# Keys of the attention made ahead in three slots instead of two, and three weight sums moved to earlier mixer steps

## The diff under test

Keys take three slots: the object for tile t projects, copies and rotates tile t, casts tile t-1 (`turned`), and subtracts and transposes tile t-2 (`split`). RK has two buffers. DVE's key cast moves from behind the residual to behind the queries' cast. One more attention step (9) has a key object, for the low part and transpose of key 15. The first weight sum moves to the end of mixer step 2, the other two to the end of step 3.

```diff
-    RQ = sb("RQ", [P, D]); RK = sb("RK", [P, D])
+    RQ = sb("RQ", [P, D]); RK = [sb(f"RK{i}", [P, D]) for i in range(2)]
...
-            self.last = t - 1 if t > 0 else None
+            self.turned = t - 1 if 0 <= t - 1 < B else None
+            self.split = t - 2 if 0 <= t - 2 < B else None
...
-            rotate(pool, KS[:], kcos, ksin, self.t, rkA, rkB, RK, rk_prod, rk_done)
+            rotate(pool, KS[:], kcos, ksin, self.t, rkA, rkB, RK[self.t % 2], rk_prod, rk_done)
 
         def cast(self, dve):
-            t = self.last
+            t = self.turned
...
         def low(self, pool):
-            t = self.last
+            t = self.split
...
         def transpose(self, sp):
-            t = self.last
+            t = self.split
...
             queries(0)
+            if key is not None:
+                key.cast(dve)
             rowmax(1, 1)
             residual(4)
-            if key is not None:
-                key.cast(dve)
             rowmax(1, 2)
...
-            return attn["Key"](t, 5) if BESIDE <= s and t <= B else None
+            return attn["Key"](t, 5) if BESIDE <= s and t < B + 2 else None
...
-                    if s >= M_END - ffw["n_w"] and s < M_END:
-                        ffw["magnitudes"](act, s - M_END + ffw["n_w"])
+                    if s == 2:
+                        ffw["magnitudes"](act, 0)
+                    if s == 3:
+                        ffw["magnitudes"](act, 1)
+                        ffw["magnitudes"](act, 2)
```

More of the change, by code:

```diff
@@ L767, in cast @@
             ka = KA[t % 2][:].rearrange("p h (r d) -> p h r d", d=HD)
-            dve.tensor_copy(ka[:, :, 0:3:2], RK[:].rearrange("p (h d) -> p h d", d=HD).unsqueeze(2)
+            dve.tensor_copy(ka[:, :, 0:3:2], RK[t % 2][:].rearrange("p (h d) -> p h d", d=HD).unsqueeze(2)
                             .broadcast_to([P, H, 2, HD])).then_inc(k1_done, 1)
         def low(self, pool):
-            t = self.last
+            t = self.split
             if t is None:
@@ L776, in low @@
             pool.wait_ge(k1_done, t + 1)
-            nc.gpsimd.tensor_tensor(ka[:, :, HD:2 * HD], RK[:].rearrange("p (h d) -> p h d", d=HD),
+            nc.gpsimd.tensor_tensor(ka[:, :, HD:2 * HD], RK[t % 2][:].rearrange("p (h d) -> p h d", d=HD),
                                     ka[:, :, 0:HD], ALU.subtract).then_inc(k2_done, 1)
         def transpose(self, sp):
-            t = self.last
+            t = self.split
             if t is None:
```

## The program it belongs to

```python
x = layernorm(x + attn(x, Wi, Wf, Wg, Wo, g_norm_weight))      # gated recurrence, ternary weights
x = layernorm(x + xattn(x, ctx, pos, pos, Wq, Wkv, Wout, bout)) # cross attention, 32 heads of 8
x = layernorm(x + ffn(x, w_gate, w_up, w_down))                 # gated FFN, ternary weights

# in xattn
k, v = split(ctx @ Wkv); q, k = rope(q), rope(k)
w = softmax(q @ k.T / sqrt(8)); y = (w @ v) @ Wout + bout
# in ffn, for each of the three weights
scale = mean(abs(w)) + 1e-5; wq = clip(round(w / scale), -1, 1)
```

## Where the time went without the edit

| | us |
|---|---|
| median of three runs | 429.61 |
| lowest, highest run | 425.11, 430.48 |
| profiled execution | 427.01 |
| its span, first to last instruction | 425.3 |
| PE busy | 294.7 (69%) |
| DVE busy | 287.3 (68%) |
| ACT busy | 238.9 (56%) |
| POOL busy | 208.9 (49%) |

### One profiled run, no edit

One profiled execution on the slowest core, in us unless ns is written; L12 is line 12 of the kernel. 1 busy time (PEld: TensorE's weight loads), 2 busy tenths in 40 slices (PEclk: granted clock), 3 DMA queues, 4 the chain that ended last, 5 costly groups with the idle time before them and its releaser, 6 DMA issues.

```text
span 425.3 us, 9278 instructions
## 1 busy us (share of the span) xinstructions
PE 294.7 (69%) x3172; PEld 192.9 (45%) x3172; DVE 287.3 (68%) x627; ACT 238.9 (56%) x473; POOL 208.9 (49%) x489
## 2 busy tenths in 40 slices
PE   0353677876754676649459496999999847888972
PEld 0232455654543443435336253656666523455541
DVE  3878699998757755246244442888888346999982
ACT  4263467888522214325235233777767734899994
POOL 3322478666597536360642614455541202467674
PEclk9995689999775659577586655999999868999998
DMA  7980011121111212120211202121120000011011
GB/s 212 330 218 20 2 25 25 27 40 35 25 25 26 49 29 40 35 48 6 51 27 27 50 2 52 28 53 28 30 48 9 2 0 0 3 37 37 27 36 63
DMA packets 50744, 19.43 MB, mean 46 GB/s; under 512 B 42000, under 2 KB 49936, under 8 KB 50704
## 3 DMA queue, kind: packets, MB, share of 16 engines
q1 hardware_dynamic: 50704, 18.90, 18.8%
HBM read 8.27 MB, written 2.10 MB: 24 GB/s over the span
## 4 chain that ended last, share of the span: by engine, by line
PE 35%; DVE 16%; issue 9%; POOL 7%; ACT 6%; SPq 5%; DMA 3%; DVEq 1%; POOLq 0%; ACTq 0%
PE psum L1102 8%; PE psum L1061 5%; PE psum L1086 5%; DVE M L969 4%; PE psum L1135 3%; SPq L796 3%; DMA qt<-MT 3%; PE psum L1046 3%; PE psum L1403 2%; SPq L785 2%; PE psum L1115 2%; PE psum L379 2%; ACT region_k L1203 1%; PE psum L739 1%; DVE region_q L1378 1%
## 5 line engine op out<-in xcount | busy, mean ns | idle before, releaser
L904 ACT ACTIVATE region_a<-psum,exp_scale 128x1024 f32<-128x1024 f32 x64 | 71.3, 1115 | 67.9 <-PE psum L1086 67.8
L969 DVE TENSOR_REDUCE M<-psum 128x8 f32<-128x1024 f32 x64 | 78.2, 1222 | 22.5 <-PE psum L1061 22.2
L1086 PE MATMUL psum<-qt,KT 32*128 32x128 f16 x512 | 30.0, 246 | 36.9 <-DMA qt<-MT 35.2
L1102 PE MATMUL psum<-region_a,region_k 128*32 128x128 f32 x1024 | 46.4, 305 | 0.3 <-ACT region_a L904 0.3
L777 POOL TENSOR_TENSOR KA<-RK,KA 128x256 f16<-128x256 f32 x16 | 10.8, 676 | 60.9 <-DVE KA L768 60.8
L1086 PEld LDWEIGHTS psum<-qt,KT 32*128 32x128 f16 x512 | 18.3, 106 | 47.2 <-DMA qt<-MT 36.8
L1403 PE MATMUL psum<-FW,FXT 128*128 128x512 f16 x128 | 31.0, 386 | 7.3 <-DVE FXT L1383 5.4
L1061 PE MATMUL psum<-KT,qt 32*128 32x128 f16 x512 | 28.7, 238 | 9.7 <-DVE M L969 8.0
L1102 PEld LDWEIGHTS psum<-region_a,region_k 128*32 128x32 f32 x1024 | 26.7, 118 | 17.4 <-issue 13.4
L987 DVE RECIPROCAL rs<-psum 128x32 f32<-128x32 f32 x16 | 5.6, 353 | 37.3 <-PE psum L1115 37.3
L1061 PEld LDWEIGHTS psum<-KT,qt 32*128 32x128 f16 x512 | 16.3, 101 | 24.6 <-DVE M L969 13.6
(11 more groups left out here) (209 smaller groups left out, 805.9 us busy)
## 6 DMA issues: line engine op xcount, KB each, us to landing
X<-in_x_dram SPq DMA_DIRECT2D x4, 512.0 KB, 6.9
out_dram<-X SPq DMA_DIRECT2D x16, 128.0 KB, 1.7
region_k<-in_L_ffn_w_gate_dram SPq DMA_DIRECT2D x1, 1024.0 KB, 11.4
region_k<-in_L_ffn_w_up_dram SPq DMA_DIRECT2D x1, 1024.0 KB, 9.8
region_k<-in_L_ffn_w_down_dram SPq DMA_DIRECT2D x1, 1024.0 KB, 10.8
qt<-MT SPq DMA_DIRECT2D x64, 2.0 KB
region_w<-in_L_attn_Wi_dram SPq DMA_DIRECT2D x1, 256.0 KB, 3.6
region_w<-in_L_attn_Wf_dram SPq DMA_DIRECT2D x1, 256.0 KB, 3.5
```

Source lines behind the costliest of these rows:

```text
L904: act.activation(PB[c % 2], ps_P, ACT.Exp, scale=exp_scale[:, 0:1]).then_inc(exp_done, 1)
L969: dve.tensor_reduce(M[:, j:j + 2, n:n + 4], ps_L, AX.X, ALU.max).then_inc(max_done, 1)
L1086: ins = pe.matmul(ps_P[:, b, k], KT[rows, t, n + k], QT[t % NB][rows, n + k], start=True, stop=True, tile_position=(R * (j + b), 0))
L1102: ins = pe.matmul(ps_v[R * g:R * g + R, c], V[t % NV][:, h], PB[c % 2][:, g // 2, 2 * (g % 2) + e], start=(e == 0), stop=(e == 1), tile_po ...
```

## Timing with the edit

Change in run time: -10.6%.

| | before | after |
|---|---|---|
| median, us | 430.05 | 385.17 |
| lowest, highest run, us | 425.11, 431.16 | 380.35, 387.57 |
| profiled execution, us | 427.01 | 384.70 |
| its span, us | 425.3 | 382.9 |
| mean granted clock | 0.828 | 0.886 |

The median before now holds a fourth run. The ratio is 0.894 with a 95% interval of 0.882 to 0.906: faster, by about 45 us. The forecast was 382 us in a range of 376 to 396.

What follows compares the result with a forecast made beforehand. The prediction took waits to bound the kernel: PE waits for maxima held on SP behind a key's transpose, itself waiting for POOL and DVE's cast. 427.0 - 43.9 (attention) - 0.75 (weight sums) = 382.4, 382 us, range 376 to 396.

Steps and rivals of the forecast that it cites:

- The chain: Attention key steps: low part behind the cast, transpose behind it on SP, so maxima leave 6.2 us late.
- Low part and transpose one step later: Attention key steps: maxima leave 0.5 us late at most; 0.2 us carried per key step, ends 0 and 0.8.
- Steps 5 to 7: Attention: three key steps of 8.9 us each, from 182.3 to 209.0, at a clock of 1.00.
- Step 8: Attention, a key step without a projection: 8.3 us, ending at 217.3.
- Rival 1: Attention key steps: POOL too late, wait moves, PE's clock stays low, five steps of 13.3 us; 403 us, chance 0.10.
- Step 3: Attention, first with a stall: PE moves up 2.0 us, from 173.44 to 171.4; the stall stays at 4 us.
- The cast's move at nothing: DVE in key steps: moving the key's cast earlier costs nothing beyond the 0.2 us; without cover 2 us in all.
- The magnitudes: Three weight sums on ACT, moved earlier in the mixer: 0.75 us less net; ends 3.4 less and 1 more.
- step 4: Mixer: about 11 us with the sums. Attention: begins at the low clock, 10.85 us, ends 8.9 and 13.3.
- The sum: Whole kernel: 427.0 less 43.9 in attention and 0.75 for the weight sums gives 382.4 us.
- step 9: Attention, carrying a key's low part and transpose: 8.1 us instead of 9.96, ending at 225.4 instead of 269.32.
- Rivals 2 and 3: Low part still waits, through the means: 415 us, 0.03; PE without rests held at 1.2 GHz: 444 us, 0.02.

## Review

### Why the prediction was right, and where its steps were off

*The chain, right.* The prediction said that the low part's wait for the cast of its own slot holds SP and, behind it, the maxima by 6.2 us per key step, and that a third slot ends this. Slot and cast taken apart show it: 386.0 us with the slot and no earlier cast (the sums moved), 418.3 with the cast alone.

*Low part and transpose one step later, half right.* "The maxima leave 0.5 us late at most" held in step 6 (0.0) and nearly in step 5 (0.6), not in step 7 (2.2). The failing term is SP's time for its issues, taken from one row each. In step 7 the transpose's issue took 2.40 us instead of 1.23 (1.90 and 2.05 in two other executions with this order); with 1.23 the maxima would have left 1.0 us late, since the low part itself ended only 0.28 us before they were ready. In step 5, and in step 7 of the kernel with the keys alone, the transpose took 1.23, but the four transfers behind it 3.11 and 3.46 instead of some 2.7. No run tells what makes these issues longer. Steps 5 to 7 took 28.6 us instead of 26.7. The prediction's upper end for this term also rests on a misread row: the 1.69 us count from the issue of the last transfer, not from its end like the 1.13. Counted alike, PE went on 1.10 us after SP's issues (220.34 to 223.04), so the transpose ahead had not made the landing longer.

*Step 8, wrong by 3.9 us.* It was put at 8.3 us, with no stall ahead of it. There was one, of 1.98 us, and a granted clock of 0.59 followed; it took 12.16. Rival 1's mechanism thus came true in one of the five steps it was priced for, and more than half of the lateness is the term above; with the transpose out of the way the wait is gone and the last key steps take 8.1 to 8.4 us. That the whole 3.9 us follow from the wait is not shown: in the same kernel's second profile step 8 took 9.38 us behind a wait of 1.63.

*Step 3, better than forecast, by something not forecast.* The move by 2.0 us was forecast, from 173.44 to 171.4; it ended at 168.28, 5.2 us earlier. The step's own part fell short: measured from the maxima, the low part came 2.1 us earlier, as forecast, but the four transfers took 3.49 us instead of 2.67, so PE went on only 1.4 us earlier. The sums give 0.65 of the rest. Another 3.3 us come between L244 of the mixer's step 8 and the maxima of attention step 2 (151.37 before, 147.38 after), before any key stall, and 0.2 were lost behind them. PE's work at the start of the drain ran at the full clock this time (L447's eight took 1.16 us, and L379's eight behind them 1.99). The kernels with late sums have 2.07, 2.08, 1.64 and 1.70 there, but some with early sums have 1.67 and 1.90 as well, and the time from L244 to the maxima is 42.2 to 44.4 us with early sums and 43.5 to 45.5 with late ones. So this is not the sums' alone, and its cause stays open.

*The cast's move at nothing, right.* 386.0 against 385.2 us, no difference that these runs can tell.

*The magnitudes, undersized.* The net of 0.75 us matches the mixer's rows (0.65), and step 4 at 11.67 us matches the 11 forecast. Three pairs of medians have about 4 us in total, none of them clear of noise by itself; the forecast looked at the mixer alone.

*The sum.* By the prediction step 9 ended at 225.4; it ended at 228.79, 3.4 us late: 3.1 gained up to step 3, and lost 0.5 in step 4, 1.9 in steps 5 to 7, 3.9 in step 8, 0.3 in step 9. The 3.1 hold the 0.65 that the forecast counted apart. From there to the end 1.8 us less than before were needed. So 384.70 for the profiled execution instead of 382.4 is two errors of opposite sign, each larger than what is left: the mechanism was right, and that the time came this close is in part luck. Rivals 2 and 3 did not occur: POOL waits nowhere for the key's cast, and the steps without keys still take 8.08 us at clock 1.00.

### What to carry to other kernels

A queue that sends transfers in program order makes its slowest input everyone's: here a transpose that waits for a late subtraction held four ready transfers by some 6 us in each key step, and PE behind them. Look for the wait ahead of the one that the profile names, and give the late chain a slot more instead of shaving its links: the third slot was worth 41 us, the earlier cast 13 without it and nothing with it. Where an issue stands just ahead of an urgent one, don't size it from a single row; move it behind the urgent one.

### What the runs showed of the hardware that was not expected

PE's granted clock is not a function of the step's own code. Attention step 4, with the same order in it and no wait for the maxima ahead of it, took 8.43 us at 1.00 in one kernel and 11.84 at 0.63 to 0.64 in two others whose only edit is in the mixer. Two profiles of the changed kernel itself show 12.16 us at 0.59 and 9.38 us at 0.82 in step 8. Single profiled executions therefore can't settle 3 us here.

A cast on DVE beside POOL does make both longer. By the timeline of the changed kernel in step 3:

```profile
161.66 0.88 DVE L957 CAST region_qa<-RQ 128x512 f16<-128x512 f32 x1 [0.47 <-POOL RQ L724]
162.46 0.95 DVE L769 CAST KA<-RK 128x512 f16<-128x512 f32 x1
...
162.21 0.91 POOL L853 TENSOR_TENSOR X<-X,boutS 128x256 f32<-128x256 f32 x1
163.08 0.85 POOL L845 TENSOR_TENSOR region_qa<-RQ,region_qa 128x256 f16<-128x256 f32 x1
```

The casts take 0.42 and POOL's two operations 0.73 and 0.67 where they lie alone. Over all sixteen tiles L845 takes 716 ns on average here and 669 with the cast late. The rule of the Trainium skill, SBUF — State Buffer, section "Who interferes with whom", that the later of the two is held up, agrees in kind with these rows. The prediction's estimate of 1 to 3 us for it did not show between the two places of the cast (385.2 and 386.0 us), where the scatter of the runs is as large.
